# Group norm and output inside the tap block, tables loaded behind x, four x buffers, a later maximum and an earlier conv

## Chip, cores and metric

One Trainium2 chip, 8 cores, each with half the channels (64) of one of four images. The metric is device microseconds of the slowest core for one execution. The engines are TensorE (PE; its weight loads are PEld), VectorE (DVE), ScalarE (ACT), GpSimd (POOL) and SyncE (SP), of which SP only issues DMAs; "SPq" is its queue.

## What is computed

```python
# x: (4, 128, 128, 128). First part: attention on the last 32x32 patch of each image
y2 = conv1x1(x, Wf, bf); m2, v2 = mean/var of y2 over the image       # all pixels of all 4 images
for _ in range(4):                                                    # four layers
    stopped = stopped | ftest_decision(patch)                         # from mean/var of conv1x1(patch, Wf, bf)
    patch = where(stopped, patch, conv1x1(softmax(Q K) V, Wr, br) + patch)
x1 = x with the last patch replaced
# Second part: w1 (128 -> 32), group norm, relu, deformable 3x3 conv, w3 (32 -> 128), group norm, relu, + x1
h = relu(group_norm(conv1x1(x1, w1)))
offset = conv3x3(h, w_off)                                            # 18 channels: dy, dx of 9 taps
h2 = sum over taps k of w_def[k] * bilinear sample of h at (y + ky + dy, x + kx + dx)
out = relu(group_norm(conv1x1(h2, w3))) + x1
```

## The kernel before, in words

`phase1` (lines 131 to 727) runs the attention and streams x. Its SP loads `proj`, `patch` and `others` (L267 to 269) and then x in 16 steps of 1.97 MB (L275) into `RING = 3` buffers; step s waits until PE has finished step s - 3. Each engine runs the list that `schedule` (L248) writes: the parts of a layer (`project`, `half`, `logits`, `mix`, `update`) with units of x between them, two units for each step, 8 units in each of the four layers. ACT copies a step's y1 rows at L339 (`y1_copied`). POOL first issues four DMAs for the tables (L294, L295: `sel32`, `fixed`, `w36`, `wbd`, 2.66 MB), clears buffers, waits for the tables, casts three of them (L316, L318), and then waits for nine copied steps and makes three copies into `shifted` (L323). After the last layer a chain of small DVE operations makes the group norm's scale, and ACT's Relu on `shifted` (L377) waits for POOL's six (`tables_step`).

`phase2` (lines 730 to 1177) works in 8 chunks of 16 rows, with 9 taps each: 72 slots s. In a slot PE computes the tap's offsets by two matmuls (L1024 from `pxd`, L1026 from `pyd`), ACT makes `away`, `ydown` and `ady` (L937 to L943), DVE `hat` (L1092, `triangle`) and three products into `planes` (`weigh`), one of which takes `hatp`, POOL's product (L887, `positive`). Three slots make one row of taps; PE samples it in two steps n (`sample`, L1062), and two steps later adds it up (`add_taps`, L1036). Each engine's order is written out by hand. PE's step n is: offsets of one slot, `add_taps(n - 2)`, the fills of `uses(n)`, offsets of a second slot if there is one, `sample(n)`. Ahead of step 0 are the fill of chunk 0's conv and the offsets of slots 0 to 3.

The offsets' input of chunk t is made by: the 3x3 conv of `shifted` on PE (`fill(("conv", 0), t)`, L1002, at step `CONV_STEP(t)`), ACT's copy to `x36` (L929), DVE's maximum for the far test (`reach`, L1135, after slot `SEEN(t)`), POOL's four cuts into three bf16 terms (L896 to L902, two after slot `SEEN(t)` and two after the next, chunk 0 ahead of all slots), and 8 DMAs of SP into `pxd` and `pyd` (`place_cuts`, L842; for chunk 0 ACT issues four of them, L967). `load_shifted` and `load_strips` (L820, L831) bring the rows of the next chunks from `xdp`, and `xown` is loaded into `xres` (L860). At the start SP stores `xst` to `xdp` in four DMAs (L848).

In the last chunk, after slot 64, POOL does an all-reduce of the far maximum over the partitions (L917), and DVE makes `flag` of it after slot 71 (L1170). After the block, `phase3` reads the flag into registers and branches to a general path if any offset is over 1 (not taken with these inputs); behind it stands a barrier. `phase4` is a block of its own: bn_aggr and a matmul with `same` (L1422, L1405), twelve small DVE operations with one Sqrt, then 16 parts of 512 columns: ACT Relu (L1414), DVE add of `xres` (L1435), and two SP stores of 128 KB (64 partitions x 2 KB, L1399).

```python
CONV_STEP = lambda t: max(1, 2 * K * (t - 1) - 2)
SEEN = lambda t: max(K + 3, TAPS * (t - 1) + 2)
CUT_AT = ((0, (0, 1)), (1, (2, 3)))
```

## Time and profile before

| what | us |
|---|---|
| median of 3 runs (523.77 to 529.79) | 525.45 |
| the profiled execution, its own time | 522.91 |
| span of its slowest core, core 3 | 521.1 |
| spans of the eight cores | 514.1 to 521.1 |
| mean granted clock of core 3, and of the other cores | 0.858, 0.864 to 0.897 |
| busy: PE, PEld, DVE, ACT, POOL | 406.4, 275.3, 316.1, 211.0, 123.1 |
| start of PE's first matmul; of the tap block; of the chain of `phase4`; of the first store | 17.49; 162.42; 492.95; 498.99 |

All rows are of core 3. The granted clock is a share of 2.4 GHz: 1.00 is the upper level, 0.50 the lower (1.2 GHz), a value between them a mean of both. A row of the timeline is start, length, engine, line, operation, out<-in with shapes, count, and in brackets how long the engine was idle before it and what ended the idle time. Rows with a count over 1 are merged and may hold gaps.

### The profile page before, as it was taken

How to read it: one execution, taken by the hardware profiler on the slowest of the kernel's cores; microseconds unless marked ns; L12 is line 12 of the kernel's file. 1: busy time of each engine (PE TensorE's matmuls, PEld its weight loads, DVE VectorE, ACT ScalarE, POOL GpSimd, SP SyncE). 2: the span in 40 equal slices, each digit the busy share in tenths (PEclk: the TensorE clock that was granted, in tenths of full speed). 3: DMA queues.
4: the chain of work that ended last, by engine and by line, in shares of the span. 5: the costliest groups of instructions: out<-in, count | busy, mean ns of one | idle time of the engine just before them, and what ended most of it. 6: DMA issues, size and time to landing. Idle time of an engine off the chain costs nothing. (4 is left out here: it accounts for less than half of the span.)

```text
span 521.1 us, 19136 instructions; the slowest of 8 cores (514.1 to 521.1 us)
## 1 busy us (share of the span) xinstructions
PE 406.4 (78%) x8520; PEld 275.3 (53%) x8520; DVE 316.1 (61%) x584; ACT 211.0 (40%) x426; POOL 123.1 (24%) x132
## 2 busy tenths in 40 slices
PE   0666989896927169499999999999999999699300
PEld 0222534453322026378778788787777887488200
DVE  0224655664475095469688697796885974660281
ACT  1301313131104165156565565565664655441080
POOL 6020000400000234134252262442622621310000
PEclk9997978786656557699999999999999999799855
DMA  8996999898201840452606207034062020000058
GB/s 239 336 314 200 293 280 308 285 314 285 47 1 31 194 69 3 96 117 59 117 5 117 56 17 155 5 79 95 9 115 56 19 66 3 3 3 4 4 128 194
DMA packets 62039, 61.52 MB, mean 118 GB/s; under 512 B 34256, under 2 KB 49680, under 8 KB 61440
## 3 DMA queue, kind: packets, MB, share of 16 engines
q1 hardware_dynamic: 60912, 56.97, 42.2%
q0 software_dynamic: 464, 2.79, 1.5%
q8 instruction: 69, 1.13, 0.9%
q10 hardware_dynamic: 576, 0.48, 0.3%
q14 instruction: 18, 0.15, 0.1%
HBM read 51.33 MB, written 6.46 MB: 111 GB/s over the span
## 5 line engine op out<-in xcount | busy, mean ns | idle before, releaser
L1062 PE MATMUL ps_v<-planes,xT 32*32 32x252 f32 (+5 forms) x5376 | 128.2, 312 | 0.0
L1062 PEld LDWEIGHTS ps_v<-planes,xT 32*32 32x32 f32 x5376 | 99.2, 107 | 31.0 <-issue 11.9
L887 POOL TENSOR_SCALAR hatp<-hat 128x512 f32<-128x512 f32 x72 | 66.6, 924 | 179.4 <-DVE hat L1092 165.1
L1092 DVE TENSOR_SCALAR hat<-away 128x512 f32<-128x512 f32 x72 | 42.0, 583 | 70.1 <-ACT away L937 70.1
L1036 PEld LDWEIGHTS ps_sum<-vs,wbd 128*128 128x128 f32 x576 | 79.4, 194 | 7.6 <-issue 1.0
L937 ACT ACTIVATE away<-ps_d 128x512 f32<-128x512 f32 x72 | 43.4, 603 | 97.6 <-PE ps_d L1024 97.6
L1036 PE MATMUL ps_sum<-vs,wbd 128*128 128x140 f32 (+2 forms) x576 | 79.5, 289 | 0.5 <-issue 0.5
L1108 DVE SCALAR_TENSOR_TENSOR planes<-ydown,hat 128x512 f32<-128x512 f32 x72 | 64.8, 899 | 0.8 <-ACT ady L943 0.6
L1100 DVE SCALAR_TENSOR_TENSOR planes<-ydown,hatp 128x512 f32<-128x512 f32 x72 | 49.1, 682 | 9.1 <-POOL hatp L887 9.1
L1102 DVE SCALAR_TENSOR_TENSOR planes<-ady,hat 128x512 f32<-128x512 f32 x72 | 54.3, 754 | 0.0
L404 PE MATMUL ps_y<-xr,w_in 128*32 128x480 f32 x256 | 44.1, 724 | 4.4 <-issue 1.5
L942 ACT ACTIVATE ydown<-ps_y 128x512 f32<-128x512 f32 x72 | 43.0, 597 | 10.4 <-DVE planes L1100 9.8
L949 ACT ACTIVATE vs<-ps_v 128x504 f32<-128x504 f32 (+1 forms) x96 | 42.9, 517 | 9.4 <-PE ps_v L1062 9.4
L1024 PE MATMUL ps_d<-pxd,sel 128*128 128x512 bf16 x72 | 29.5, 410 | 19.2 <-DMA pxd<-cuts 11.8
L943 ACT ACTIVATE ady<-ps_y 128x512 f32<-128x512 f32 x72 | 43.7, 607 | 0.0
L1026 PE MATMUL ps_y<-pyd,sel 128*128 128x512 bf16 x72 | 29.3, 407 | 10.6 <-ACT ady L943 10.6
L528 DVE BATCH_NORM_STATS2 y2stat<-ps_y 128x6 f32<-128x480 f32 x32 | 21.1, 658 | 22.5 <-PE ps_y L404 22.3
L423 PE MATMUL ps_k<-patch,proj 128*32 128x512 f32 x32 | 18.7, 717 | 17.5 <-DMA others<-in_patches 17.5
L1015 PE MATMUL ps_side<-sums,w3r 128*64 128x112 f32 x256 | 25.8, 265 | 1.6 <-DVE sums L1126 0.9
L1002 PE MATMUL ps_side<-shifted,w 96*32 96x448 f32 x192 | 23.4, 582 | 3.1 <-ACT shifted L957 3.1
L339 ACT ACTIVATE xres<-ps_y 128x256 f32<-128x256 f32 x16 | 6.2, 385 | 47.2 <-PE ps_y L413 47.2
L1015 PEld LDWEIGHTS ps_side<-sums,w3r 128*64 128x64 f32 x256 | 22.4, 136 | 3.3 <-issue 1.0
(213 smaller groups left out, 452.2 us busy)
## 6 DMA issues: line engine op xcount, KB each, us to landing
xr<-in_x SPq DMA_DIRECT2D x16, 1920.0 KB, 13.0
shifted<-xd_padded SPq DMA_DIRECT2D x21, 320.0 KB, 4.9
xres<-in_xown SPq DMA_DIRECT2D x16, 256.0 KB, 4.0
out<-h_all SPq DMA_DIRECT2D x32, 128.0 KB, 2.4
xw<-xd_padded SPq DMA_DIRECT2D x28, 80.0 KB, 3.4
xd_padded<-xres SPq DMA_DIRECT2D x4, 520.0 KB, 7.3
others<-in_patches SPq DMA_DIRECT2D x1, 1536.0 KB, 15.7
h_all<-in_sel POOLq DMA_DIRECT2D x1, 1152.0 KB, 15.5
```

Source lines behind the costliest of these rows:

```text
L404: mm = nc.tensor.matmul(ps_y2[IMG[b], h, 0:UNIT], wf, xr[:, j, b, h * UNIT:(h + 1) * UNIT], start=True, stop=True)
L887: in_turn(nc.gpsimd.tensor_scalar(hatp[:, s % 2, :], hat[:, s % 2, :], -1.0, 1.0, ALU.mult, ALU.mult), hatp_ready, s + 1)
L937: nc.scalar.activation(away[:, s % 2, :], ps_d[:, :], ACT.Abs).then_inc(away_ready, 1)
L942: nc.scalar.activation(ydown[:, s % 2, :], ps_y[:, :], ACT.Copy)
L943: nc.scalar.activation(ady[:, s % 2, :], ps_y[:, :], ACT.Abs).then_inc(y_ready, 1)
L949: done = nc.scalar.activation(vs[:, V_AT[g]:V_AT[g + 1]], ps_v[:, g, 0:K * WIDTHS[g]], ACT.Copy)
L1015: nc.tensor.matmul(target[:, :, STRIDE * q:STRIDE * q + STRIDE], w3[:, q, :], sums[:, GROUP * b * STRIDE:GROUP * (b + 1) * STRIDE], start= ...
L1036: mm = nc.tensor.matmul(ps_sum[:, SUM_AT[g]:SUM_AT[g + 1]], wbd[:, TURN[g], K * ky + kx, :], vs[:, V_AT[g] + kx * WIDTHS[g]:V_AT[g] + (kx ...
L1062: mm = nc.tensor.matmul(out[IC * quad:IC * quad + IC], xT[part, t % 2, at + r * WINDOW:at + (r + 1) * WINDOW], moving, start=(r == i0 + ky ...
L1100: nc.vector.scalar_tensor_tensor(target, ydown[:, s % 2, :], 0.0, hatp[:, s % 2, :], ALU.max, ALU.mult).then_inc(planes_ready, 1)
L1102: nc.vector.scalar_tensor_tensor(target, ady[:, s % 2, :], -1.0, hat[:, s % 2, :], ALU.add, ALU.mult)
L1108: nc.vector.scalar_tensor_tensor(target, ydown[:, s % 2, :], 0.0, hat[:, s % 2, :], ALU.min, ALU.mult)
```

## The change

Five things. (1) POOL issues the table loads and makes their casts after `y1_copied` has reached 13, behind its copies to `shifted`; `RING` is 4. (2) The cuts of chunk 0 are made by DVE, before `reach(0)`. (3) The conv of chunk 1 is filled in step 0 and not in step 1, and its `reach` and cuts follow slot 3 and not slot 6. (4) The all-reduce comes after the last slot, and `flag` is made after the output. (5) The work of `phase4` stands at the end of the block of `phase2`, with 18 stores: chunk 0 in two halves of two stores of 128 KB, chunks 1 to 7 in two stores of 256 KB each; the old `phase4` is called in the general path alone, and SP's wait for the stores is the program's last instruction.

```diff
-CONV_STEP = lambda t: max(1, 2 * K * (t - 1) - 2)
+CONV_STEP = lambda t: max(0, 2 * K * (t - 1) - 2)
-SEEN = lambda t: max(K + 3, TAPS * (t - 1) + 2)
+SEEN = lambda t: max(K, TAPS * (t - 1) + 2)
+STORES = 2 * (CHUNKS + 1)
...
-        RING = 3
+        RING = 4
+        TABLES_AFTER = STEPS - RING + 1
...
             def _(pool):
-                for dst, src in ((sel32, a["sel"]), (fixed, a["fixed"]), (w36[:, :, :], a["w36"]), (wbd[:, :, :, :], a["wbd"])):
-                    pool.dma_start(dst, src).then_inc(first_loaded, 16)
...
+                pool.wait_ge(y1_copied, -(-FIRST_ROWS // SROWS))
+                for n in range(K):
+                    lo, hi = max(1 - n, 0), min(W + 1 - n, W)
+                    in_turn(nc.gpsimd.tensor_copy(shifted[IC * n:IC * n + IC, HALO:, lo:hi], y1rows[0:IC, 0:FIRST_ROWS, lo + n - 1:hi + n - 1]))
+                pool.wait_ge(y1_copied, TABLES_AFTER)
+                for dst, src in ((fixed, a["fixed"]), (sel32, a["sel"]), (w36[:, :, :], a["w36"]), (wbd[:, :, :, :], a["wbd"])):
+                    pool.dma_start(dst, src).then_inc(first_loaded, 16)
                 pool.wait_ge(first_loaded, 16 * FIRST_LOADS)
                 in_turn(nc.gpsimd.tensor_copy(sel2[:, :, :, :], sel32[:, :, :, :]))
                 for n in range(2):
                     in_turn(nc.gpsimd.tensor_copy(pxd[:, n, :], fixed[:, :]))
...
+                for t in range(CHUNKS):
+                    for lo, hi in ((0, 1), (1, 2)) if t == 0 else ((0, 2),):
+                        sp.wait_ge(out_added, 2 * t + hi)
+                        for h in range(2):
+                            place = HCHUNK * (2 * t + h)
+                            sp.dma_start(out[:, place + BANK * lo:place + BANK * hi], h_all[OWN * h:OWN * h + OWN, t * HCHUNK + BANK * lo:t * HCHUNK + BANK * hi]
+                                         ).then_inc(out_stored, 16)
...
-                for stage in range(CUTS):
-                    cut(0, stage)
                 for s in range(SLOTS):
...
-                    if t == LAST and k == 1:
-                        last_done()
-                        pool.wait_ge(far_max, 1)
-                        in_turn(nc.gpsimd.partition_all_reduce(farall[:, :], farmax[:, :], W, bass.bass_isa.ReduceOp.max), far_all, 1)
+                last_done()
+                pool.wait_ge(far_max, 1)
+                in_turn(nc.gpsimd.partition_all_reduce(farall[:, :], farmax[:, :], W, bass.bass_isa.ReduceOp.max), far_all, 1)
...
+                act.wait_ge(gn_var_ready, 1)
+                nc.scalar.activation(t4[:, 3:4], t4[:, 2:3], ACT.Sqrt).then_inc(gn_sqrt, 1)
+                act.wait_ge(gn_ready, 1)
+                for n in range(PARTS):
+                    part = h_all[:, n * BANK:(n + 1) * BANK]
+                    nc.scalar.activation(part, part, ACT.Relu, bias=t4[:, 9:10], scale=t4[:, 8:9]).then_inc(out_scaled, 1)
...
                 turn(0)
+                dve.wait_ge(side_drained, number("conv", 0, 0))
+                link(nc.vector.tensor_copy(cuts[:, 0, :], x36[:, :]), cut_step, 1)
+                link(nc.vector.tensor_tensor(left[:, :], x36[:, :], cuts[:, 0, :], ALU.subtract), cut_step, 2)
+                link(nc.vector.tensor_copy(cuts[:, 1, :], left[:, :]), cut_step, 3)
+                nc.vector.tensor_tensor(cuts[:, 2, :], left[:, :], cuts[:, 1, :], ALU.subtract).then_inc(cut_step, 1)
                 reach(0)
...
-                    if t == LAST and k == TAPS - 1:
-                        dve.wait_ge(far_all, 1)
-                        nc.vector.tensor_scalar(flag[:, :], farall[:, :], 1.0, None, ALU.is_gt).then_inc(flag_ready, 1)
...
                 dve.wait_ge(h_counted, 2 * CHUNKS)
+                link(nc.vector.bn_aggr(stats[:, 0:2], hstat[:, :, :]), stat_step, 1)
...
+                dve.wait_ge(xres_ready, 16 * 2 * PATCH // ROWS)
+                for n in range(PARTS):
+                    dve.wait_ge(out_scaled, n + 1)
+                    nc.vector.tensor_tensor(h_all[:, n * BANK:(n + 1) * BANK], h_all[:, n * BANK:(n + 1) * BANK], xres[:, n * BANK:(n + 1) * BANK],
+                                            ALU.add).then_inc(out_added, 1)
+                dve.wait_ge(far_all, 1)
+                nc.vector.tensor_scalar(flag[:, :], farall[:, :], 1.0, None, ALU.is_gt).then_inc(flag_ready, 1)
                 dve.wait_ge(flag_ready, 1)
...
         with nc.If(far == 1):
+            nc.sync.wait_ge(out_stored, 16 * STORES)
...
-        nc.all_engine_barrier()
+            phase4(nc, h_all, hstat, xres, xres_ready, out, ps_h, last)
+        nc.sync.wait_ge(out_stored, 16 * STORES)
```

## Rows read from the trace of the kernel before

**Rows 1.** Waits of PE, 186 to 490 us: engine line waited for: total, times, longest

```profile
PE ps_y L1026 <- ACT ady L943: 9.7, 4, 6.3
PE ps_d L1024 <- DMA pyd<-cuts: 7.1, 1, 7.1
```

**Rows 2.** Page, DMA: POOL's queue, and one table's issue (KB, us to landing)

```profile
q0 software_dynamic: 464, 2.79, 1.5%
...
wbd<-in_wbd POOLq DMA_DIRECT2D x1, 1152.0 KB, 22.2
```

**Rows 3.** Timeline of the first part, PE and ACT

```profile
17.49 1.03 PE L423 MATMUL ps_k<-patch,proj 128*32 128x512 f32 x1 [17.49 <-DMA others<-in_patches]
...
35.18 0.99 PE L404 MATMUL ps_y<-xr,w_in 128*32 128x480 f32 x2 [1.41 <-DMA xr<-in_x]
...
44.46 0.26 PE L469 MATMUL ps_k<-qT,kT 32*32 32x32 f32 x1 [4.57 <-issue]
...
121.34 0.38 ACT L339 ACTIVATE xres<-ps_y 128x256 f32<-128x256 f32 x1 [4.39 <-PE ps_y L413]
...
155.53 1.35 ACT L377 ACTIVATE shifted<-shifted,gn 96x1152 f32<-96x1152 f32 x1 [4.10 <-DVE gn L720]
```

**Rows 4.** Windows: stretch, busy by engine, granted clock, DMA share, GB/s

```profile
0.00:17.50 17.50, 0.01 (x1) 0.04 (x3) 1.04 (x5) 1.49 (x2) 8.61 (x21) 1.00 0.87 263
10.00:15.00 5.00, 0.00 (x0) 0.00 (x0) 0.00 (x0) 0.00 (x0) 0.00 (x0) 1.00 0.98 346
```

**Rows 5.** Timeline of the passage into the tap block, POOL and SP's queue

```profile
167.21 5.14 SPq L848 DMA_DIRECT2D xd_padded<-xres  x4
...
169.34 0.61 POOL L896 CAST cuts<-x 128x512 bf16<-128x512 f32 x1 [68.22 <-ACT x L929]
...
173.35 5.40 SPq L842 DMA_DIRECT2D pxd<-cuts  x4
```

**Rows 6.** Timeline of the first slots, PE, ACT and SP's queue

```profile
189.36 0.59 PE L1024 MATMUL ps_d<-pxd,sel 128*128 128x512 bf16 x1
...
197.68 1.13 PE L1002 MATMUL ps_side<-shifted,w 96*32 96x448 f32 x8
...
201.11 0.60 ACT L929 ACTIVATE x<-ps_side 128x512 f32<-128x512 f32 x1 [1.11 <-PE ps_side L1007]
...
209.08 3.24 SPq L842 DMA_DIRECT2D pxd<-cuts  x4
...
217.11 0.61 PE L1024 MATMUL ps_d<-pxd,sel 128*128 128x512 bf16 x1 [7.06 <-DMA pyd<-cuts]
```

**Rows 7.** Granted clock: the page's 40 slices (13 us each), then windows as in Rows 4

```profile
PEclk9997978786656557699999999999999999799855
...
197.00:207.00 10.00, 10.00 (x198) 5.91 (x202) 4.82 (x9) 5.69 (x12) 4.25 (x5) 0.81 0.01 2
217.00:221.00 4.00, 3.89 (x42) 3.41 (x46) 2.61 (x4) 2.47 (x5) 0.93 (x1) 0.52 1.10 229
222.00:232.00 10.00, 10.00 (x235) 6.83 (x224) 5.55 (x8) 4.79 (x11) 3.12 (x4) 1.00 0.66 140
```

**Rows 8.** Behind the all-reduce: timeline of DVE, then a window

```profile
446.04 0.69 DVE L1100 SCALAR_TENSOR_TENSOR planes<-ydown,hatp 128x512 f32<-128x512 f32 x1 [9.14 <-POOL hatp L887]
...
449.00:452.00 3.00, 3.00 (x78) 1.68 (x66) 3.00 (x6) 1.12 (x3) 1.38 (x2) 0.50 0.02 5
```

**Rows 9.** The tail: timeline of DVE and SP's queue, then a window

```profile
492.95 0.59 DVE L1422 BATCH_NORM_AGGREGATE stats<-hstat 128x2 f32<-128x96 f32 x1 [5.17 <-PEq L1373]
...
498.27 11.21 DVE L1435 TENSOR_TENSOR h_all<-h_all,xres 128x512 f32<-128x512 f32 x16 [0.96 <-ACT h_all L1414]
498.99 19.96 SPq L1399 DMA_DIRECT2D out<-h_all  x32
...
503.00:508.00 5.00, 0.00 (x0) 0.00 (x0) 4.90 (x8) 5.00 (x9) 0.00 (x0) 0.50 0.90 210
```

**Rows 10.** Window in which four loads of xown, 256 KB each, run

```profile
226.00:230.00 4.00, 4.00 (x126) 2.24 (x124) 1.61 (x4) 2.03 (x4) 0.34 (x1) 1.00 0.91 238
```

More of the change, by code:

```diff
@@ L318, in _ @@
                     in_turn(nc.gpsimd.tensor_copy(pxd[:, n, :], fixed[:, :]))
-                pool.wait_ge(y1_copied, -(-FIRST_ROWS // SROWS))
-                for n in range(K):
-                    lo, hi = max(1 - n, 0), min(W + 1 - n, W)
-                    in_turn(nc.gpsimd.tensor_copy(shifted[IC * n:IC * n + IC, HALO:, lo:hi], y1rows[0:IC, 0:FIRST_ROWS, lo + n - 1:hi + n - 1]))
                 pool.wait_ge(pad_stored, 32)
@@ L727, in _, with phase2 @@
                         nc.vector.scalar_tensor_tensor(part_of, ps_y2[:, h, :], chosen[:, C:C + 1], part_of, ALU.add, ALU.add).then_inc(patch_ready, 1)
-def phase2(nc, patch, xdp, xst, gn, h_all, hstat, flag, xres, xres_ready, xown, first, last):
+def phase2(nc, patch, xdp, xst, gn, h_all, hstat, flag, xres, xres_ready, xown, out, out_stored, first, last):
     with ExitStack() as ctx:
@@ L740, in phase2 @@
         wbd, sel2, w36, pxd, pyd, shifted, xw = first
-        w3, last_loaded = last[0], last[-1]
+        w3, same, g3, b3, last_loaded = last
+        PARTS = 2 * CHUNKS
+        stats = sb("stats2", [C, 3])
+        t4 = sb("t42", [C, 10])
         away = sb("away", [C, 2, BANK])
@@ L1084, in _, with link @@
                     fill(use)
+                pe.wait_ge(stats_ready, 1)
+                nc.tensor.matmul(ps_d[:, 0:2], same[:, :], stats[:, 0:2], start=True, stop=True).then_inc(means_made, 1)
             @block.vector
             def _(dve):
+                def link(ins, s, n):
+                    ins.then_inc(s, 1)
+                    dve.wait_ge(s, n)
                 def triangle(s):
@@ L1184, in phase3 @@
         sem = lambda n: ctx.enter_context(nc.semaphore(n))
+        w3 = last[0]
         ident = sb("ident3", [C, C])
@@ L1371, in _, with phase4 @@
                     dve.wait_ge(far_h_counted, 2 * CHUNKS)
-        nc.all_engine_barrier()
-def phase4(nc, h_all, hstat, xres, xres_ready, out, last):
+            phase4(nc, h_all, hstat, xres, xres_ready, out, ps_h, last)
+        nc.sync.wait_ge(out_stored, 16 * STORES)
+def phase4(nc, h_all, hstat, xres, xres_ready, out, ps, last):
     with ExitStack() as ctx:
@@ L1459, in program @@
             phase1(nc, a, patch, xdp, xst, gn, h_all, first, last)
-            phase2(nc, patch, xdp, xst, gn, h_all, hstat, flag, xres, xres_ready, a["xown"], first, last)
-        phase3(nc, a, xdp, h_all, hstat, flag, last[0])
-        phase4(nc, h_all, hstat, xres, xres_ready, out, last)
+            phase2(nc, patch, xdp, xst, gn, h_all, hstat, flag, xres, xres_ready, a["xown"], out, out_stored, first, last)
+        phase3(nc, a, xdp, h_all, hstat, flag, xres, xres_ready, out, out_stored, last)
 def constants():
```

18 lines of the change are left out of this document (14 added, 4 removed).

## Prediction

> **What bounds the kernel now.** I read first who TensorE (PE) waits for in the tap stage, then the start, then the passage between the two parts, then the tail.
>
> The wait view of 186 to 490 us [rows 1] is short: in 300 us PE stands still for 9.7 us on ScalarE (ACT, 6.3 of it in one wait) and for 7.1 us on one DMA of the cuts. All else is PE's own work, so in this stage a faster neighbour gains nothing and a removed PE wait counts in full. Ahead of it the stretches are serial: PE starts at 17.49 us when the last patch DMA lands, and the passage into the tap stage is a chain from VectorE (DVE) and GpSimd (POOL) to DMA queues. After the taps there is a block change, a short chain of small DVE operations, sixteen Relu and add pairs, and a tail in which only stores run.
>
> **The change part by part.** The sum is made against the profiled execution's 522.91 us (span 521.1, 1.8 around it); that is 2.5 us under the median of 525.45.
>
> *Tables behind x, four x buffers.* POOL's queue carries 2.79 MB [rows 2], nearly all of it the four tables, while PE waits for the patches [rows 3]. Until 17.5 us the core's DMA moves 263 GB/s x 17.5 = 4.60 MB [rows 4]. What PE's first matmuls and the set-up need (proj 0.26, patch 0.52, others 1.57, weights and w_in 0.37) is 2.73 MB, so 1.87 MB were something else; `wbd` took 22.2 us to land [rows 2], so the tables were being served all that time. At the 346 GB/s of the next row [rows 4] they cost 1.87 / 0.346 = 5.4 us. The far ends are 0 (the 1.87 MB were x, which stays) and 7.7 us (2.66 MB at 346). I take 5.4. The fourth x load is then issued at once and not when step 0's buffer comes free; PE's one wait for x on the way, 1.41 us at 35.18, should go, as x comes 2.66 MB / 0.346 = 7.7 us sooner and its user only 5.4. Of layers 1 to 3 I count nothing: the wait view shows no PE wait for x there, only TensorE's own gaps, as the 4.57 us "issue" gap ahead of 44.46 [rows 3], which I expect to stay. If a deeper backlog of x doubles this gap, the gain is 2.2. Sum: 5.4 + 1.4 = 6.8, with ends 0 and 9.
> The tables now leave POOL when x step 12 is copied. At most they then need 22.2 us to land [rows 2] and a few for four issues and three casts, 28 in all by my estimate; ACT's first Relu on `shifted`, which asks for them, comes 155.53 - 121.34 = 34 us after that copy [rows 3]. They are hidden with 6 us to spare; with less cover they cost what they overrun. POOL's three copies to `shifted` move ahead of them, so nobody waits behind the queue's wait.
>
> *First cuts on DVE.* POOL starts its four instructions at 169.34 and SP issues at 173.35 when they are done [rows 5]. DVE's add of the same size is 0.70 [rows 9], and a cast with one input should be no longer: at most 2.8 us, by my guess 2.3, instead of 4.0. But SP is busy with the four stores to `xd_padded` until 167.21 + 5.14 = 172.35 [rows 5]; only ACT's half can start 1.7 sooner. The later half decides: 1.0 us. Ends 0 (the DMA engines are busy with the stores) and 1.7. `reach(0)` comes 2.3 later on DVE, which has nothing else until PE's first offsets, 8 us on.
>
> *Second offsets.* Now the conv of chunk 1 is filled in step 1, drained at 201.11, cut by POOL between its `hatp` instructions, issued from 209.08 on in 6.5 us, and PE gets it at 217.11 after 7.06 us idle [rows 6]. It then runs four microseconds at 0.52 of its clock, where before it had 0.81 [rows 7]. With the fill in step 0 it begins right after PE's offsets of slot 4, at 189.36 + 0.59 = 189.95 [rows 6]. The same fill took 201.11 - 197.68 = 3.4 us [rows 6] at 0.81, so some 5.0 at 0.50: 195.0, drained 195.6. POOL, now asked for cuts at slots 3 and 4, needs four instructions and one `hatp`, 6 us, and the queues 8.0 (209.08 to 217.11): 209.6. PE would reach that point at 210.0 as now, or about 1.3 sooner, since its clock rises from an earlier start of heavy work. So the wait shrinks to about 1, PE resumes at 209.6 instead of 217.11, and the half clock's loss of 4 x (1 - 0.52 / 0.81) = 1.4 goes: 7.5 + 1.4 = 8.9. What is late next: DVE and POOL stand at slot 3 until 195.6 (DVE 3 us, then `reach(1)`), and slot 5 ends near 203. PE asks for it at about 205, so this stays covered by 2 us; without that cover it costs up to 3. Ends 4 and 9.5.
>
> *The maximum over partitions.* The all-reduce sits in front of POOL's `hatp` of slot 65. DVE waits 9.14 us for that `hatp`, and PE in its turn 6.3 us for what ACT makes next [rows 8, 1]; then PE has half its clock, 1.2 GHz [rows 8], for an estimated 5 us, 2.5 us of loss. Behind the last slot the all-reduce lies beside PE's last 20 us and the output, and its flag is asked for only after the sixteen adds: even at twice the 9.14 us it is covered. Gain 8.8, ends 6.3 and 9.
>
> *The tail.* bn_aggr now waits 5.17 us from the last bn_stats, for the block's end, the flag and the next block [rows 9]; inside one block it follows at once: 5.1. The stores: DVE adds sixteen parts at 0.70 each [rows 9] and SP issues 32 stores in 19.96 us, 0.62 each for 128 KB [rows 9], 210 GB/s. If the issue of a 256 KB store costs SP no more, 18 take it 12 us, less than the transfers, and the DMA engines decide; if it doubled with the size, nothing would be gained, which is the lower end. At 0.90 busy with 210 GB/s there is little left in them; four-kilobyte rows ran at 238 GB/s in the loads of `xown` at 0.91 [rows 10]. 4.19 MB / 0.238 = 17.6 us, plus the 2.1 that the last store needs now after its issue, 19.7 against 22.1: gain 2.4. Ends: 0 at 210 GB/s, and 7.9 at the 346 of [rows 4] (12.1 + 2.1, when DVE's 11.2 us nearly bound it). The block end, flag and jump, up to 5.2 us, now come after SP's last issue, at about 12 + 5.2 = 17: under the transfers' 19.7.
> The row shows 210 GB/s when the stores go from 64 partitions each, alternating halves [rows 9]. The Trainium skill (SBUF — State Buffer, "Can I just issue two DMAs to hit both halves?") says that a transfer's partitions decide which ports it reaches, that 64 of them reach half, and that two DMAs on the two halves don't add up. By its 218 GB/s the stores would take 19.2 us and gain 0.8; it is a rival below.
>
> Sum: 6.8 + 1.0 + 8.9 + 8.8 + 5.1 + 2.4 = 33.0, so 489.9 in the profiled execution's terms and 491 to 492 in those of the median. I say 491.
>
> **Rivals.**
> *A: the store rate stays.* It is set by the 64 partitions and not by the size of a store. For: 0.90 busy now [rows 9]. Against: 238 GB/s at the same 0.91 in [rows 10]. Then 2.4 falls away: 493.5.
> *B: the start gives nothing.* Four x loads in the queues delay the patches or PE's instructions as the tables did. For: the DMA engines are 0.98 busy from 10 us on [rows 4], and PE's gap of 4.57 us has no other releaser [rows 3]. Against: patches are ahead of x in the same queue. Then 6.8 falls away: 498.
> *C, slower: TensorE's clock.* PE is granted 0.81 at 197 to 207 (between its levels of 0.50, 1.2 GHz, and 1.00, 2.4 GHz), then idles 7 us, then 1.00 from 222 to the end [rows 7]. If that idle is what ends the 0.81, removing it leaves PE there: 1 / 0.81 - 1 = 0.235 us more for each us of PE work, 62 us over some 265 us of tap work after 222, in all 552. It outweighs all gains from 140 us at 0.81 on. Against: the slices of the page show the clock falling to half and coming back to under 1.0 before [rows 7], so idle alone didn't end it.
> *D: the change does less than it says*, when DVE's stand at slot 3 moves PE's wait to `planes`: 8.9 becomes 5, and 495.
>
> **How the numbers follow.** Forecast 0.50; A 0.17, B 0.15, D 0.08; better than the forecast by 4 or more (stores near 300 GB/s) 0.05; C, other slower ends and no change together 0.05. The ends of the unknown terms, taken together by halves, give 482 below (489.9 less 4.5 of the stores, less 2 of the start) and 501 above (B with D). No single term but C reaches back to 525. A measurement of this kernel can tell about 1% from no change; faster by over that 0.95, within it 0.02, slower 0.03.
>
> **What would show it.** First matmul near 12 us; the tables' casts before 145; no DMA wait over 2 us in PE between slot 8 and 9; no gap at slot 65; bn_aggr within 0.1 us of the last bn_stats; GB/s in the last 15 us (238 against 210). Wrong it would be with the first matmul still near 17, with a granted clock under 1.0 after 230 us, or with DVE waits at slot 3 that reach PE.

## The result, and the profile after

The changed kernel took 498.65 us (median of 4 runs, 496.69 to 503.47); the kernel before, run beside it, 527.62. The ratio is 0.9462, with a 95% interval of 0.935 to 0.957; it leaves out one execution of each kernel (550.85 before, 503.47 after) that was slow, with the cores of one die at a lower granted clock. The profiled execution took 496.69 us (span 495.0, on core 4), against 522.91 before: 26.2 us less, where 33.0 were forecast. The forecast of 491 us was too low, inside its range of 482 to 501.

First the stages, because no single line tells where the time went. For each core I took five points: PE's first matmul, the last of the sixteen copies of `y1` from PSUM, PE's first `ps_d` matmul (the offsets of slot 0), the last `bn_stats`, and the first add of the output. The lengths between them are means over eight cores. The length from slot 0 to slot 9 is a median, since some cores lack records there, and so is that from slot 9 to the last `bn_stats`.

| us | first matmul | to last copy | to slot 0 | to slot 9 | to last bn_stats | to first add | to the end |
|---|---|---|---|---|---|---|---|
| before | 17.8 | 117.7 | 41.2 | 35.6 | 271.0 | 11.1 | 23.1 |
| after | 14.9 | 117.7 | 40.8 | 29.1 | 260.5 | 5.8 | 21.2 |
| difference | -2.9 | 0.0 | -0.4 | -6.5 | -10.5 | -5.3 | -1.9 |
| forecast | -5.4 | -1.4 | -1.0 | -7.5 | -10.2 | -5.1 | -2.4 |

The mean span fell from 517.4 to 490.0. The middle of the kernel and the block change came out nearly as worked out; the start, with the first cuts, gave 3.3 of 7.8.

**The start.** Two answers of the after trace up to the first matmul, the window (columns as in [rows 4]) and the DMA queues (core 4):

```profile
0.00:15.80 15.80, 0.01 (x1) 0.04 (x2) 1.04 (x5) 1.49 (x2) 6.44 (x17) 1.00 0.86 222
```

```profile
DMA packets 1095, 3.50 MB, mean 222 GB/s; under 512 B 384, under 2 KB 384, under 8 KB 967
...
q1 hardware_dynamic: 599, 3.00, 73.3%
...
q0 software_dynamic: 64, 0.13, 2.2%
```

Before, 4.60 MB passed until 17.5 us at 263 GB/s [rows 4], and the queues had (core 3)

```profile
q1 hardware_dynamic: 533, 2.75, 55.3%
q0 software_dynamic: 222, 1.49, 24.6%
```

Now it is 3.50 MB, 1.10 less and not 1.87, and at 222 GB/s. POOL's queue (q0) fell from 1.49 MB to 0.13, but SP's queue (q1), which carries patches and x, grew from 2.75 to 3.00. In the means of the eight cores 4.46 MB at 250 GB/s became 3.44 MB at 231. The tables are hidden: on core 4 POOL has made their casts by 135.6 us, and ACT's Relu on `shifted` still waits 4.10 us for DVE's scale, as before [rows 3]. Further on, PE's waits in phase 1, after, on core 3 (20 to 150 us):

```profile
PE ps_k L471 <- issue: 10.7, 3, 4.3
PE ps_q L471 <- issue: 4.5, 2, 3.9
```

No wait for x is left, as forecast. But the gaps that have no releaser (the 4.57 us one in [rows 3] is of them; on core 3 before, the two lines had 7.9 and 2.6 us) are longer in sum: 20.3 us a core on average against 16.2, while the waits for x that went were 2.8. The stretch to the last copy is as long as before.

What these gaps are can be read from the DMA records. Core 3, after, the longest gap of PE, and what the queue that the profile calls "instruction" moved from 36.5 to 38 us:

```profile
39.20 0.26 PE L471 MATMUL ps_k<-qT,kT 32*32 32x32 f32 x1 [4.30 <-issue]
```

```profile
q8 instruction: 1, 0.02, 4.1%
```

This one block of 16 KB passes from 36.87 to 37.85, and PE goes on 1.35 us later. All 53 such gaps over 0.8 us of the eight cores end 1.1 to 1.6 us behind a block of that queue, and all 46 before (1.2 to 1.6); by chance one in eleven would. They hold nearly all of the 20.3 us. So PE stands there for its next instructions, which come over the same DMA engines as x (0.89 busy from 20 to 140 us on core 4). That the longer backlog of x makes these gaps longer is likely, but not shown apart.

**The passage and the first slots.** Timeline, core 4, after:

```profile
162.40 5.07 SPq L854 DMA_DIRECT2D xd_padded<-xres  x4
162.44 0.60 ACT L939 ACTIVATE x<-ps_side 128x512 f32<-128x512 f32 x1 [1.62 <-PE ps_side L1023]
...
165.15 0.69 DVE L1172 TENSOR_TENSOR cuts<-left,cuts 128x512 bf16<-128x512 f32 x1
...
167.51 6.43 SPq L848 DMA_DIRECT2D pxd<-cuts  x4
...
175.62 0.61 PE L1040 MATMUL ps_d<-pxd,sel 128*128 128x512 bf16 x1 [13.24 <-DMA pxd<-cuts]
...
204.45 0.39 PE L1040 MATMUL ps_d<-pxd,sel 128*128 128x512 bf16 x1 [1.88 <-DMA pyd<-cuts]
```

DVE has the cuts 3.4 us after ACT begins to copy the conv, but SP is still at its four stores until 167.47, and then four small issues take it 6.43 us, where they took 5.40 before [rows 5]: the lead is lost in the queue. At slot 9 the wait is 1.88 where it was 7.06 [rows 6] (means of the six cores with all records: 2.0 and 7.9). The four microseconds behind it, on cores 4 and 5:

```profile
204.40:208.40 4.00, 3.95 (x74) 3.24 (x78) 3.74 (x6) 2.47 (x5) 0.93 (x1) 0.69 0.77 174
```

```profile
203.40:207.40 4.00, 4.00 (x118) 3.40 (x117) 3.40 (x6) 2.47 (x5) 0.93 (x1) 1.00 1.10 223
```

Before, every core had some 4 to 5 us at the lower level there (0.52 in [rows 7]); now three of the six have 3.4 us of it and three none. In lost time it is 2.4 us a core before and 0.8 after. The window of 200 us behind the first slots, and the stretch where the all-reduce was in the way before [rows 8]:

```profile
240.00:440.00 200.00, 198.79 (x4920) 158.38 (x4920) 159.34 (x246) 118.24 (x246) 75.20 (x73) 1.00 0.29 56
440.00:462.00 22.00, 21.97 (x553) 19.02 (x551) 6.33 (x10) 6.90 (x16) 1.98 (x3) 1.00 0.01 4
```

PE is granted its full 2.4 GHz from 240 us to 462: the rival of a clock that stays at 0.81 did not come. There is no gap at slot 65.

**The tail.** Timeline of DVE and of SP's queue, then two windows:

```profile
467.69 0.69 DVE L1153 BATCH_NORM_STATS2 hstat<-h_all 128x6 f32<-128x512 f32 x1 [1.72 <-ACT h_all L941]
468.42 0.59 DVE L1201 BATCH_NORM_AGGREGATE stats<-hstat 128x2 f32<-128x96 f32 x1
...
473.51 11.21 DVE L1214 TENSOR_TENSOR h_all<-h_all,xres 128x512 f32<-128x512 f32 x16 [0.95 <-ACT h_all L1003]
474.23 15.15 SPq L879 DMA_DIRECT2D out<-h_all  x18
484.64 0.15 DVE L1217 TENSOR_SCALAR flag<-farall 128x1 int32<-128x1 f32 x1
```

```profile
476.00:488.00 12.00, 0.00 (x0) 0.00 (x0) 8.62 (x14) 8.00 (x12) 0.00 (x0) 0.50 0.87 257
...
492.00:495.00 3.00, 0.00 (x0) 0.00 (x0) 0.00 (x0) 0.00 (x0) 0.00 (x0) 0.50 0.07 16
```

`bn_aggr` follows the last `bn_stats` by 0.04 us (5.17 before [rows 9]). The bytes move at 257 GB/s against 210 (260 from 484 to 492) and are through at about 492. But the last 3 us carry no stores at all (16 GB/s): the end is not where the bytes end. SP's 18 issues took 15.15 us and not 12, and the program ends 5.6 us behind the last of them.

### The profile page after: what moved, and what is told of

Same layout as the page of the kernel before. It is cut to its first block, busy times and chain, and to the rows that moved or that the text cites. A ratio compares the mean times of both kernels' runs of the same rounds, so it can differ in the third digit from the quotient of the medians.

```text
span 495.0 us, 19096 instructions; the slowest of 8 cores (485.5 to 495.0 us)
## 1 busy us (share of the span) xinstructions
PE 392.2 (79%) x8520; PEld 270.0 (55%) x8520; DVE 317.8 (64%) x588; ACT 210.6 (43%) x426; POOL 120.8 (24%) x128
## 4 chain that ended last, share of the span: by engine, by line
PE 49%; DVE 6%; SPq 4%; issue 3%; DMA 1%; POOL 1%; ACT 1%; DVEq 0%; POOLq 0%; ACTq 0%
PE ps_v L1078 21%; PE ps_sum L1052 13%; PE ps_side L1031 5%; PE ps_d L1040 4%; SPq L848 3%; PE ps_side L1018 3%; PE ps_y L1042 3%; DVE h_all L1214 2%; SPq L854 1%; DMA pyd<-cuts 1%; DVE planes L1124 1%; PE ps_side L1033 1%; DVE hat L1114 1%; DMA pxd<-cuts 0%; DVE xres L1160 0%
## 5 line engine op out<-in xcount | busy, mean ns | idle before, releaser
L1078 PE MATMUL ps_v<-planes,xT 32*32 32x252 f32 (+5 forms) x5376 | 124.1, 304 | 1.2 <-issue 1.2
L900 POOL TENSOR_SCALAR hatp<-hat 128x512 f32<-128x512 f32 x72 | 67.9, 943 | 200.3 <-DVE hat L1114 193.8
L1078 PEld LDWEIGHTS ps_v<-planes,xT 32*32 32x32 f32 x5376 | 97.3, 105 | 30.1 <-issue 11.3
L1052 PEld LDWEIGHTS ps_sum<-vs,wbd 128*128 128x128 f32 x576 | 78.0, 191 | 8.2 <-issue 0.8
L1114 DVE TENSOR_SCALAR hat<-away 128x512 f32<-128x512 f32 x72 | 41.2, 572 | 59.5 <-ACT away L947 59.5
L1052 PE MATMUL ps_sum<-vs,wbd 128*128 128x140 f32 (+2 forms) x576 | 78.4, 286 | 1.2 <-issue 0.5
L406 PE MATMUL ps_y<-xr,w_in 128*32 128x480 f32 x256 | 41.3, 677 | 4.3 <-issue 2.9
L1040 PE MATMUL ps_d<-pxd,sel 128*128 128x512 bf16 x72 | 28.9, 402 | 15.9 <-DMA pxd<-cuts 13.2
L530 DVE BATCH_NORM_STATS2 y2stat<-ps_y 128x6 f32<-128x480 f32 x32 | 21.1, 658 | 21.2 <-PE ps_y L406 20.8
L425 PE MATMUL ps_k<-patch,proj 128*32 128x512 f32 x32 | 16.8, 650 | 15.8 <-DMA others<-in_patches 15.8
L318 POOL COPY shifted<-xres 32x2286 f32<-32x2286 f32 (+1 forms) x3 | 6.3, 2086 | 84.6 <-ACT xres L341 84.5
## 6 DMA issues: line engine op xcount, KB each, us to landing
xr<-in_x SPq DMA_DIRECT2D x16, 1920.0 KB, 14.5
```

What stands on the lines that cost most here:

```text
L900: in_turn(nc.gpsimd.tensor_scalar(hatp[:, s % 2, :], hat[:, s % 2, :], -1.0, 1.0, ALU.mult, ALU.mult), hatp_ready, s + 1)
L1040: nc.tensor.matmul(ps_d[:, :], sel2[:, 0, k, :], pxd[:, t % 2, :], start=True, stop=True).then_inc(d_filled, 1)
L1052: mm = nc.tensor.matmul(ps_sum[:, SUM_AT[g]:SUM_AT[g + 1]], wbd[:, TURN[g], K * ky + kx, :], vs[:, V_AT[g] + kx * WIDTHS[g]:V_AT[g] + (kx ...
L1078: mm = nc.tensor.matmul(out[IC * quad:IC * quad + IC], xT[part, t % 2, at + r * WINDOW:at + (r + 1) * WINDOW], moving, start=(r == i0 + ky ...
L1114: nc.vector.tensor_scalar(hat[:, s % 2, :], away[:, s % 2, :], 1.0, -1.0, ALU.min, ALU.add).then_inc(hat_ready, 1)
```

## The experiments

Stage lengths as in the table above; "before" and "after" stand there. The first four ran on one chip, where the kernel before took 531.28 us, the next four on another (522.3), the last four on a third (523.58); so ratios are compared, not times. Stretches that an edit does not touch show how far a profile can be trusted: to the first matmul 14.3 to 14.9 with the changed start, 41.0 to 41.5 from the last copy to slot 0 with the passage as before, and 271.0 and 272.9 behind slot 9.

| us | first matmul | to last copy | to slot 0 | to slot 9 | to last bn_stats | to first add | to the end | ratio to before |
|---|---|---|---|---|---|---|---|---|
| tables alone | 15.2 | 119.7 | 41.5 | 36.1 | 272.9 | 11.4 | 23.1 | 0.989 (0.980 to 0.999) |
| conv alone | 18.2 | 123.5 | 41.0 | 29.0 | 270.6 | 11.3 | 23.1 | 0.980 (0.971 to 0.989) |
| all-reduce alone | 18.1 | 120.5 | 45.7 | 35.4 | 262.5 | 11.5 | 23.1 | 0.995 (0.990 to 1.000) |
| three x buffers | 15.2 | 120.7 | 41.0 | 29.2 | 262.2 | 5.9 | 21.5 | 0.946 (of medians) |
| x held | 13.9 | 117.9 | 40.8 | 28.9 | 259.5 | 5.9 | 21.3 | 0.944 (0.941 to 0.947) |
| cuts ahead of stores | 14.6 | 118.2 | 37.2 | 36.9 | 259.6 | 5.9 | 21.3 | 0.957 (0.949 to 0.965) |
| cuts on POOL | 14.8 | 117.9 | 46.0 | 29.1 | 260.2 | 5.8 | 21.3 | 0.959 (0.955 to 0.962) |
| stores on SP and POOL | 14.8 | 117.3 | 40.8 | 28.9 | 261.0 | 5.8 | 21.6 | 0.946 (0.943 to 0.950) |
| all-reduce, code back | 17.9 | 117.3 | 41.1 | 35.6 | 263.7 | 11.5 | 23.1 | 0.988 (0.980 to 0.996) |
| changed kernel again | 14.5 | 117.9 | 40.9 | 29.0 | 261.1 | 5.8 | 21.3 | 0.943 (0.937 to 0.949) |
| stores on SP and ACT | 14.3 | 117.5 | 41.0 | 28.9 | 260.4 | 5.9 | 20.8 | 0.946 (0.940 to 0.952) |
| three edits together | 13.8 | 124.0 | 37.9 | 28.8 | 259.3 | 5.9 | 21.0 | 0.943 (0.935 to 0.950) |

**Parts done alone.** The tables:

```diff
-                for dst, src in ((sel32, a["sel"]), (fixed, a["fixed"]), ...):
-                    pool.dma_start(dst, src).then_inc(first_loaded, 16)
+                pool.wait_ge(y1_copied, TABLES_AFTER)
+                for dst, src in ((fixed, a["fixed"]), (sel32, a["sel"]), ...):
+                    pool.dma_start(dst, src).then_inc(first_loaded, 16)
```

> The kernel before with one part of the change: POOL's four tables are loaded once 14 steps of x are copied, behind POOL's copies to shifted; x keeps three buffers. My theory after the result: the tables' bytes leave the first stretch, but what they leave is partly filled by x and the rate of what remains is lower, so the first matmul comes 2.5 to 3.5 us earlier than in the kernel before (mean of eight cores 17.8, so 14.3 to 15.3), and the whole time falls by 2.5 to 3.5 us. The rival that I forecast: 1.87 MB at 346 GB/s, the first matmul 5.4 us earlier (12.4) and the time as much shorter. A second rival: the first matmul gains but the gaps of TensorE with no releaser in phase 1 grow by as much, and the time stays.

The first matmul came at 15.2, 3.0 us sooner than in the two runs beside it that leave the start alone (18.2, 18.1): my theory after the result holds there and the forecast's 5.4 falls. The interval of the whole time, 0.2 to 2.0%, holds both sums and tells them not apart. The second rival is in part borne out: PE's gaps with no releaser are 18.1 us a core, against 14.3 and 15.1 in those two runs, while the waits for x fell from 3.8 to 1.1. SP's queue moved 3.01 MB until the first matmul (2.70 before, in the means) with three x buffers too, so it is not the fourth buffer that fills the place.

The conv of chunk 1:

```diff
-CONV_STEP = lambda t: max(1, 2 * K * (t - 1) - 2)
+CONV_STEP = lambda t: max(0, 2 * K * (t - 1) - 2)
-SEEN = lambda t: max(K + 3, TAPS * (t - 1) + 2)
+SEEN = lambda t: max(K, TAPS * (t - 1) + 2)
```

> The kernel before with the conv of chunk 1 filled in step 0 and its cuts taken from slot 3. Theory: slot 9's offsets come some 6.5 to 7.9 us sooner after the first offsets (35.6 us on most cores before), with one DMA wait of about 2 us left on PE, and another 1 us or so is won from the half clock behind the old wait: time 7 to 9 us shorter (ratio 0.983 to 0.987). Rival (the forecast's D): the wait moves to planes and only 5 us are won.

Slot 9 comes 6.6 us sooner after slot 0, and on core 3 PE's wait is

```profile
PE ps_d L1024 <- DMA pyd<-cuts: 1.5, 1, 1.5
```

The theory holds, the rival D does not. The stretch behind slot 9 is 0.4 shorter, but it is 1.9 longer with the tables alone, which do not touch it, so it cannot tell whether the 1.4 for the half clock came. The granted clock can: behind slot 9 it costs 1.4 us a core here, against 2.4 before, and 0.8 and 0.6 in the two profiles of the changed kernel.

The all-reduce and the flag:

```diff
-                    if t == LAST and k == 1:
-                        last_done()
-                        pool.wait_ge(far_max, 1)
-                        in_turn(nc.gpsimd.partition_all_reduce(...), far_all, 1)
+                last_done()
+                pool.wait_ge(far_max, 1)
+                in_turn(nc.gpsimd.partition_all_reduce(...), far_all, 1)
...
-                    if t == LAST and k == TAPS - 1:
-                        dve.wait_ge(far_all, 1)
-                        nc.vector.tensor_scalar(flag[:, :], ...)
...
                 dve.wait_ge(h_counted, 2 * CHUNKS)
+                dve.wait_ge(far_all, 1)
+                nc.vector.tensor_scalar(flag[:, :], ...)
```

> The kernel before with the all-reduce and the flag moved behind the last slot and the last bn_stats. Theory: PE's 6.3 us wait and some 2.5 us of half clock behind it go, so slot 9's offsets to the last bn_stats (271.0 us before) becomes about 262; the all-reduce lies beside PE's last 20 us and the flag costs under 0.3 us at the block's end: 8.5 to 9 us shorter (ratio 0.983). Rival: the flag or the all-reduce is late for the block's end and takes back 2 us or more, which would show in the gap from the last bn_stats to bn_aggr (5.2 before).

The stretch behind slot 9 shrank by 8.5 as expected, yet the time fell by 0.5% (interval 0.0 to 1.0%) and not 1.7%. Neither theory had the reason. The table shows the place: from the last copy to slot 0 it takes 45.7 us, 4.5 more, in a stretch that the edit does not touch. POOL's timeline there, core 5:

```profile
161.18 0.61 POOL L896 CAST cuts<-x 128x512 bf16<-128x512 f32 x1 [64.47 <-ACT x L928]
168.82 1.14 POOL L898 TENSOR_TENSOR left<-x,cuts 128x512 f32<-128x512 f32 x1 [7.03 <-issue]
170.03 0.61 POOL L900 CAST cuts<-left 128x512 bf16<-128x512 f32 x1
```

POOL stands for 7.03 us between its first and its second instruction of the cuts, waiting for nothing that the profile shows. On all eight cores this gap is 7.0 to 8.0. In the kernel before it is 0.3 on all, as on core 5:

```profile
167.33 1.14 POOL L898 TENSOR_TENSOR left<-x,cuts 128x512 f32<-128x512 f32 x1 [0.32 <-POOL cuts L896]
```

The same gap appeared in an experiment made for another question, below.

**The first cuts on POOL again.**

```diff
-                link(nc.vector.tensor_copy(cuts[:, 0, :], x36[:, :]), cut_step, 1)
-...
+                for stage in range(CUTS):
+                    cut(0, stage)
```

> The changed kernel with the first cuts on POOL again. Theory: worth 0 to 0.5 us, since SP's issue of the cuts' loads waits for its stores until 1.5 us after DVE's cuts are done, and POOL would end its four instructions (4.0 us) 0.5 us later than DVE; first offsets at 173.4 to 173.9 (mean). Rival, as forecast: 1.0 us or more.

Both were wrong: it takes 5.2 us more from the last copy to slot 0, and a ratio of 0.959 against 0.946 and 0.943. Core 4:

```profile
157.79 0.61 POOL L909 CAST cuts<-x 128x512 bf16<-128x512 f32 x1 [28.05 <-ACT x L941]
165.56 1.14 POOL L911 TENSOR_TENSOR left<-x,cuts 128x512 f32<-128x512 f32 x1 [7.16 <-issue]
```

What the two kernels share shows in the order in which POOL's instructions stand in the built program (no time is in it). The kernel before:

```
L898 ISA
L898 TENSOR_TENSOR left<-x,cuts 128x512
...
L917 ISA
L917 ISA farall<-farmax 128x1
L887 ISA
L887 TENSOR_SCALAR hatp<-hat 128x512 x7
```

An ISA row that the program does not write stands ahead of the first two-input operation, ahead of the all-reduce, and again behind it. Where the all-reduce comes last, the third row is gone. The traces have each as two short instructions of POOL's sequencer; at the first cuts, core 5 of the kernel before and of the all-reduce alone:

```profile
L898 POOLq MODIFY_POOL_CONFIG  x2: 3/6/8, 167.2 to 167.2; - x2
```

```profile
L898 POOLq MODIFY_POOL_CONFIG  x2: 4/4/4, 161.8 to 161.8; - x2
```

The same pair is followed by the TENSOR_TENSOR after 0.1 us in the one and after 7.0 us in the other. So I took these rows for loads of POOL's code, and the 7 us for what an execution pays when the one before it has left the all-reduce's code behind. The test puts one instruction of the other kind behind the all-reduce:

```diff
+                nc.gpsimd.tensor_scalar(farmax[:, :], farall[:, :], 1.0, None, ALU.mult).then_inc(far_all, 1)
+                pool.wait_ge(far_all, 2)
```

> The kernel before with the all-reduce and the flag moved, as in the run that moved them alone, and one more instruction on POOL behind the all-reduce: a TENSOR_SCALAR of 128x1 from farall to farmax, whose result nobody reads. In that run POOL stood 7.05 us with no releaser between its first cast and its first TENSOR_TENSOR of the cuts of chunk 0 (0.32 before), and the time fell by 0.5% only. The order of POOL's instructions shows one ISA row ahead of that TENSOR_TENSOR in every kernel, one ahead of the all-reduce, and in the kernel before one more behind it, ahead of the next hatp; where the all-reduce is the last thing that POOL does in the taken path, none follows it. Theory: these rows load code for POOL; what the all-reduce leaves loaded at the end of one execution is what the next one finds, so its first TENSOR_TENSOR has to load again, 7 us in front of everyone. With the added instruction the load back stands at the end, beside PE's work and the chain, and the next execution finds its code: the 7.05 gap is 0.3 again, the first offsets come 41 us after the last copy of x as before and not 45.7, and the whole gain of the move is seen: 8 to 9 us, ratio 0.983. Rival: the gap is from where the instructions lie, or from the move itself, and stays at 7: ratio 0.995.

The start and the end of POOL's work, core 3:

```profile
164.72 0.61 POOL L896 CAST cuts<-x 128x512 bf16<-128x512 f32 x1 [64.30 <-ACT x L930]
165.65 1.15 POOL L898 TENSOR_TENSOR left<-x,cuts 128x512 f32<-128x512 f32 x1 [0.31 <-POOL cuts L896]
...
459.00 0.38 POOL L916 PARTITION_ALL_REDUCE farall<-farmax  x1 [5.51 <-issue]
466.60 0.26 POOL L918 TENSOR_SCALAR farmax<-farall 128x1 f32<-128x1 f32 x1 [7.22 <-issue]
```

The 7 us moved from 160 us to the end, where POOL has nothing else to do; the first gap is 0.3 again on all cores, the passage 41.1. The mean span is 509.5, against 517.4 in the shown profile of before; the ratio 0.988 came out with an interval that holds the 0.983 expected, and touches 0.995 only just. The place of the stall is shown. Up to the first cuts POOL's program is the same in these two kernels and the one before, so the stall there comes from something behind it; that this is what the last execution left is the reading that fits these kernels, the one with the first cuts on POOL and the two with the tables and the conv alone (0.3). What the profiled execution ran behind is not in the traces, and another place of the code in memory is not ruled out by itself. The Trainium skill (GPSIMD Engine Reference, "2.1 Instruction dispatch") says that the first call of freshly loaded POOL code costs some 6 us and that no instruction shows it: this run's trace agrees ahead of the all-reduce, with gaps of 5.5 to 5.9 us on its eight cores, and shows more on the way back, 6.7 to 7.7.

In the changed kernel the same pair stands ahead of POOL's first `hatp`, at 157.7 us on core 4, in an idle time of 41.9 us: with DVE making the first cuts, nobody waits for it.

```profile
177.43 0.62 POOL L900 TENSOR_SCALAR hatp<-hat 128x512 f32<-128x512 f32 x1 [41.85 <-DVE hat L1114]
```

**Three x buffers in the changed kernel** (`RING = 4` to `RING = 3`).

> The changed kernel with three x buffers (tables after 14 copies instead of 13). Theory: with three buffers PE waits some 2 to 3 us for x in phase 1, while its gaps with no releaser are some 3 to 4 us shorter in sum (16 instead of 20 us), so the first offsets come within 1 us of the changed kernel's (mean 173.4) and the time is the same within 0.3%. Rival, as forecast: the fourth buffer is worth 1.4 us or more, the first offsets come at 174.8 or later.

In sum PE's gaps with no releaser are 16.2 us again and its waits for x 1.2, 17.4 together against 20.3 with four buffers. The medians' ratio is that of the changed kernel. Slot 0 was 3.5 later than in the shown profile, but the stretch to the last copy was 2.0 to 5.8 longer in all runs of that chip, so it does not tell for the rival: by the ratio, the fourth buffer is worth nothing that I can measure.

**x held until the patches have landed.**

```diff
+                sp.wait_ge(patch_loaded, 32)
                 for s in range(STEPS):
```

> The changed kernel with the first load of x issued only when both patch loads have landed. Nothing of x shares the DMA engines with the patches then: 3.0 MB up to the first matmul instead of 3.5. Theory (x fills the place that the tables left): the first matmul comes 1.5 to 2.5 us sooner (mean 14.9 now, so 12.5 to 13.4). x starts some 10 us later and its first user comes 13 us after the first matmul; 1.92 MB at 300 GB/s need 6.4, so it may still be there in time: then the first offsets come as much sooner and the time falls by 1.5 to 2.5. Rival: the patches' rate alone sets the first matmul, it stays at 14.5 or later, and the late x costs waits of 3 us or more in phase 1.

The window from 2 us to the first matmul of core 6, and what passed until then:

```profile
2.00:13.70 11.70, 0.00 (x0) 0.00 (x0) 0.00 (x0) 1.49 (x2) 4.97 (x8) 1.00 0.89 241
```

```profile
DMA packets 928, 2.86 MB, mean 209 GB/s; under 512 B 384, under 2 KB 384, under 8 KB 800
```

With tables and x both out of the way the first matmul comes at 13.9. That is 1.0 sooner than in the shown profile and 0.6 sooner than in the second one of the changed kernel, and not 1.5 to 2.5; neither theory holds. 2.86 MB are what is left, moved at 241 GB/s from 2 us on. Slot 0 came at 172.6; the two kernels below that differ from the changed one in their output stores alone had 172.9 and 172.7, so no gain is told there. The ratio is not distinguishable from that of the changed kernel.

**SP issues the cuts' loads ahead of its four stores.**

```diff
+                place_cuts(0)
                 sp.wait_ge(xd_made, 1)
                 for q in range(QUARTERS):
                     ...
-                place_cuts(0)
```

> The changed kernel with SP issuing the four pxd loads of chunk 0 ahead of its four stores to xd_padded (2.08 MB) and not behind them. Theory: the first cuts on DVE gain nothing now because SP's stores and their bytes stand ahead of the cuts' loads: cuts are made 3.5 us after the conv, at 165.9 in the profile, and PE starts 9.8 later. With the order turned round PE's first offsets come 3 to 5 us sooner after the conv of chunk 0. The stores come 4 us later, so chunk 1 is later: its conv is filled between slots 4 and 5 and then asks for its input, loaded behind the stores, and part of the gain is lost again before slot 9; time 0 to 4 us shorter. Rival: the loads of the cuts take their 8 us whatever lies beside them (their 16 small issues decide), the first offsets do not move, and the time is 2 or more longer.

Core 4, columns as before:

```profile
167.63 3.55 SPq L848 DMA_DIRECT2D pxd<-cuts  x4
...
171.23 5.27 SPq L855 DMA_DIRECT2D xd_padded<-xres  x4
173.14 0.61 PE L1040 MATMUL ps_d<-pxd,sel 128*128 128x512 bf16 x1 [8.57 <-DMA pyd<-cuts]
```

The four issues take 3.55 us instead of 6.43 and PE starts 5.5 behind the first of them instead of 8.1: the 2.08 MB of stores were what ate DVE's lead. But chunk 1 is late by 7.8, and the time rose (0.957).

**The stores of the output on two queues.**

```diff
-                        for h in range(2):
+                        for h in (0,):
 ...
+                        pool.wait_ge(out_added, 2 * t + hi)
+                        for h in (1,):
```

> The changed kernel with the stores of the second half of the partitions issued from POOL's queue, those of the first half from SP's as now. Theory: the end of the changed kernel is set by SP, whose 18 issues take 15 us, with the block's end and the jump 5 to 6 us behind its last issue, while the bytes are through 3 us earlier. With 9 issues on each queue the last is out right after the last add: the bytes decide, and from the first add to the end it takes 19 us instead of 21.2: time 1.5 to 3 us shorter. Rival A: the stores' rate falls back to 210 GB/s or the software queue is slow: no gain. Rival B: the end hangs on something else behind the last add and stays at 21.2.

Core 3, whose first add starts at 470.4 and whose span is 491.7:

```profile
471.15 11.03 SPq L879 DMA_DIRECT2D out<-h_all  x9
```

```profile
473.00:485.00 12.00, 0.00 (x0) 0.00 (x0) 8.54 (x14) 7.92 (x12) 3.74 (x8) 0.50 0.94 324
486.00:491.00 5.00, 0.00 (x0) 0.00 (x0) 0.00 (x0) 0.00 (x0) 0.00 (x0) 0.50 0.03 7
```

The stores ran at 324 GB/s and were through by 486, 15.6 us after the first add instead of 18.5, and then nothing moved for over 5 us: rival B. The forecast's rival A, a rate fixed by 64 partitions to a store, is out twice: 257 GB/s in the changed kernel, and more with two queues. The Trainium skill (SBUF — State Buffer, "Can I just issue two DMAs to hit both halves?") says that two transfers on the two halves do not add up; here one queue that alternates halves gave 257 and two queues with a half each 324, a quarter more, and the measurement decides.

To part the two readings of the end, ACT took three stores:

```diff
-                        for h in range(2):
+                        for h in range(2 if t < 5 else 1):
 ...
+                for t in range(5, CHUNKS):
+                    act.wait_ge(out_added, 2 * t + 2)
+                    place = HCHUNK * (2 * t + 1)
+                    act.dma_start(out[:, place:place + HCHUNK], h_all[OWN:2 * OWN, ...]).then_inc(out_stored, 16)
```

> The changed kernel with three of the 256 KB stores (the second half of the partitions, the last three chunks) issued by ACT when its Relus are done, the others by SP. In the changed kernel the end comes 5.7 us behind SP's last issue and 10.2 us behind DVE's flag, on every core; with nine stores on POOL's queue the bytes were through 2.5 us sooner, but the end stood where it was, 21.3 us behind the first add, 9.2 behind the last issue. Theory 1: the block's end follows the last issue, whichever engine makes it, and POOL's queue had a wait of its own at the block's end; with ACT's three stores SP is done 2.5 us sooner and the time falls by 2 to 2.5 us: 18.7 to 19.2 us from the first add to the end (21.2 now). Theory 2: the end hangs on the last add and the flag, 10.2 us behind them whatever the queues do: it stays at 21.2.

It took 20.8 us from the first add to the end, between the two forecasts and nearer to theory 2. SP's queue, core 0 (first add 465.7, span 486.7):

```profile
466.40 14.41 SPq L879 DMA_DIRECT2D out<-h_all  x15
```

Fifteen issues took almost as long as eighteen, as the transfers behind them hold SP up; so SP was done only 0.7 sooner, and the end is 5.9 behind it. In this kernel and in the changed one the end is 5.0 to 6.0 us behind SP's last issue; with POOL's queue it is 9.4 to 10.4, and in all three 8.8 to 10.9 behind DVE's flag. The distance behind the flag varies less, which speaks for theory 2, but what runs in these last microseconds is not shown by the profile, and the three kernels do not settle which of the two sets the end.

**The changed kernel again, and three edits together.** The three edits are x held, ACT's three stores, and the stores of `xd_padded` in two parts:

```diff
+                store_quarter(0)
+                store_quarter(1)
                 place_cuts(0)
-                sp.wait_ge(xd_stored, 16 * QUARTERS)
+                sp.wait_ge(xd_stored, 16 * 2)
                 load_shifted(1)
                 load_strips(1)
+                for q in range(2, QUARTERS):
+                    store_quarter(q)
```

> The changed kernel once more, for comparison on the same chip with the runs beside it: ratio 0.943 to 0.950 by its first measurement.

> The changed kernel with three edits: x held until the patches have landed; SP stores only the first two quarters to xd_padded (1.04 MB) ahead of the cuts' loads of chunk 0, and the other two behind the loads for chunk 1; three stores of the output on ACT's queue. What they should give by the runs so far: 0.8 us at the start (first offsets 172.6 instead of 173.4 when x was held); at the first cuts most of the 3.6 us that the cuts ahead of all four stores won (last copy of x to first offsets 37.2 instead of 40.8), here without the 7.8 us that they lost again before slot 9, since what chunk 1 reads (rows 14 to 34, so quarters 0 and 1) is stored first: 38 to 39, and slot 9 still 29 us behind the first offsets; 2 to 2.5 us at the end if theory 1 of the run beside it holds, else none. In all 3 to 6 us under the changed kernel, ratio to the kernel before 0.935 to 0.942. Rival: the two stores ahead still hold up the cuts' loads and only the held x counts: under 1.5 us.

The passage is 37.9 and slot 9 stands 28.8 behind slot 0, so the order of the stores does what was expected: 2.9 us there with nothing given back. The first matmul is at 13.8. But in this profiled execution all eight cores were granted 0.87 of the clock, and the stretch to the last copy took 124.0 instead of 117.7; the whole time is the changed kernel's (0.943 both). The granted clock from 20 us to the last copy was 0.76 here, in the mean of the cores, and 0.87 to 0.89 in the two profiles of the changed kernel. The conv alone, whose edit leaves this part as it was, shows the same, 123.5 us at 0.80, so the longer stretch goes with the granted clock and need not come from the edits. A better kernel than the changed one is not shown.

## Why the prediction was right, and where it was wrong

**The start: wrong by more than half, 6.8 forecast and 2.9 measured.** The step that failed is "so 1.87 MB were something else", priced as if all of them left (5.4 us). It took all of them for tables because `wbd` was long in landing. By the queues 1.36 MB were tables; about 0.40 was x, which was there already, and 0.13 POOL's stores of padding, which stay. In the kernel after, x moved another 0.25 MB into the place, so 1.10 MB left. The price of a byte was about right at this step: in the means of the eight cores 1.02 MB and 2.9 us went, and 1.02 / 0.346 is 2.9. It does not hold further down: with x away too 0.58 MB less gave 0.6 to 1.0 us, where 346 GB/s would give 1.7.

Of the 1.4 for the fourth buffer nothing is left. The step that failed is the one on TensorE's own gaps, "which I expect to stay". The wait for x did go, but PE's gaps with no releaser grew by 4.1 us a core (2.4 in the second profile) while the waits shrank by 2.8, and the stretch kept its length. The prediction had priced such a growth as the lower end of the start (2.2 us, if the 4.57 us gap doubled). That this end is near the 2.9 is luck, as its 5.4 for the first matmul and its 4.6 for the gap were both too high. Rival B had named PE's instructions in the queues, and the trace shows that this is what PE stands for in these gaps.

**First cuts on DVE: right sign, wrong reason.** 1.0 was forecast; 0.4 is in the table, and the passage varies by 0.5 between profiles in which it is untouched. The end "0 (the DMA engines are busy with the stores)" was the true one, and turning the order round showed it. But undone, this edit costs 5.2 us: it is what hides POOL's code load. It was priced against the trace of before, in which that load does not occur; the load comes with another edit.

**Second offsets: right in the mechanism, 1.0 too high in the wait.** 6.5 for 7.5. PE's wait shrank to 1.8 to 2.2 us, forecast about 1. The half clock behind it gave back 1.6 us by the granted clock, forecast 1.4. The cover at slot 3 held: no DVE wait reached PE.

**The all-reduce: right, 8.5 for 8.8, by itself in the stretch where it stood (7.3 with the added instruction).** What the prediction lacked is that its move is felt 270 us earlier. Done alone it gave a third of its gain.

**The tail: the chain right (5.3 for 5.1), the stores 1.9 for 2.4.** Their rate was forecast at 238 GB/s and came out at 257. The step that failed is "18 take it 12 us" and with it that the block end, flag and jump come at about 17, under the transfers' 19.7. SP's issues took 15.15, some of them over 1.2 us, and the end fell 20.8 us behind the first store.

**Rivals.** B, that the start gives nothing, named 498, and that is nearer to the result than the forecast's 491. As worded it fell, since 2.9 us came, but over half of its term went its way, and x in the queues is the reason that it had given, if in part. That its number came so near is luck too: other terms missed by 1.7 us in sum. A, C and D fell on their own rows. In sum: 33.0 forecast, 26.2 in the profiled executions and 27.4 in the means; of the 5.6 missing in the means the start and the first cuts account for 4.5. The lower bound of the range does not follow from its terms: 489.9 less 4.5 and 2 is 483.4 and not 482; nothing hangs on it.

## What to carry to other kernels

Before you price bytes that leave a crowded stretch, count them by queue, and ask who else has descriptors waiting for the place. A gap of TensorE that names no releaser can be a wait for its instructions: look at what the instruction queue moved just before its end. A part of a change is not worth what it gives alone: an edit that looks idle may be the cover for another one's cost, and only undoing it in the changed kernel shows that. When an instruction that needs other code is moved to the end of a program, look at the start of the next execution.

## What the runs showed of the hardware that was not expected

- POOL stood 6.8 to 8.0 us ahead of its first two-input operation in the two kernels that make the first cuts on POOL and end its work with the all-reduce, and 0.3 in the four that use POOL otherwise after it. One TENSOR_SCALAR of 0.26 us at the end moved the stall there.
- Four DMA issues of 27 KB took SP 6.43 us while 2.08 MB of its own stores were in flight, and 3.55 us ahead of them.
- All 53 gaps of PE over 0.8 us with no releaser in the first part of the changed kernel ended 1.1 to 1.6 us behind a 16 KB block of the instruction queue.
- Stores of 256 KB from 64 partitions: 257 GB/s from one queue, 324 from SP's and POOL's together, 252 where ACT took three of them (core 0, 468 to 480 us).
